# A graph-attention block on one core: another order of folds and shifts in the first chunk, four tiles of it lifted by GpSimd, half the last chunk's masks added by VectorE

## What was changed

Chunk 0: the eight fold tasks that close chunks 0 and 1 stand earlier among VectorE's lifts, the two turns and spreads stand at earlier tiles of TensorE, values are projected ahead of the source scores, and tiles 25, 27, 29 and 31 are bent by ScalarE and lifted by GpSimd. Chunk 3: the masks of eight of the sixteen pairs are loaded as pens and added by VectorE, which lifts these tiles into two PSUM banks and adds the mask on the way out. The last four tiles of chunk 3 are multiplied left halves first, then right halves.

```diff
@@ constants
+    LAST_TILES = 4
+    JOINED = CHUNKS - 1
+    HAND_PAIRS = (2, 4, 6, 8, 10, 12, 14, 15)
     POOL_TILES = {
-        0: (),
+        0: (25, 27, 29, 31),
         1: tuple(t for t in range(TILES) if t % 2 == 1),
         2: tuple(t for t in range(TILES) if t % 2 == 1),
-        3: tuple(t for t in range(TILES) if t % 5 in (2, 4)),
+        3: tuple(t for t in range(TILES) if t // 2 not in HAND_PAIRS and (t % 2 == 1 or t % 8 == 6)),
     }
+    USES_HELD = 4
+    USES = TASKS + chunk_tasks(JOINED, HAND_PAIRS)
@@ def pen_place(n):
-        if n == IN_FIRST - 1:
-            return 7
-        if n < IN_FIRST:
-            return (0, 1, 4)[n % 3]
+        if n < IN_BACK:
+            return (0, 1, 4)[(n - IN_BACK) % 3]
         if n < IN_NEXT:
-            return (0, 1, 5, 6)[n % 4]
+            return (4, 0, 1, 7)[(n - IN_BACK) % USES_HELD]
@@ sync (DMA issue)
             def load_pens(n):
-                c, j = TASKS[n]
+                c, j = USES[n]
...
+            n = load_many_pens(IN_FIRST - n)
             sp.wait_ge(x1_ready, GROUPS)
...
+            n = load_many_pens(IN_NEXT - n)
             for i in range(2):
                 sp.wait_ge(x1_out[i], 16 * GROUPS // 2)
             load_x1(0)
-            n = load_many_pens(IN_NEXT - n)
...
             load_x1(4)
+            n = load_many_pens(min(3, len(USES) - n))
             write_rows(3)
             load_x1(5)
+            n = load_many_pens(len(USES) - n)
@@ gpsimd
             def lift(c, t):
                 pool.wait_ge(bent, lifts_by("pool", c, t))
-                pool.wait_ge(shift_kept, c)
+                pool.wait_ge(shift_kept, c + 1)
...
-                    if c > 0:
-                        for t in range(0 if j == 0 else 2 * j + 2, min(2 * j + 4, TILES)):
-                            if t in POOL_TILES[c]:
-                                lift(c, t)
-                    add_mask(c, j)
+                    for t in range(0 if j == 0 else 2 * j + 2, min(2 * j + 4, TILES)):
+                        if t in POOL_TILES[c]:
+                            lift(c, t)
+                    if c < JOINED or j not in HAND_PAIRS:
+                        add_mask(c, j)
@@ tensor
-            def attend(c, t):
+            def attend(c, t, sides=(0, 1)):
...
-                for b in range(2):
+                for b in sides:
                     mm = nc.tensor.matmul(ps[:, bank + b, :], values[:, t, :],
...
-                mm.then_inc(probs_used, 1)
+                mm.then_inc(probs_used if 1 in sides else left_attended, 1)
...
-                    attend(c, t)
+                    if c == JOINED and t >= TILES - LAST_TILES:
+                        attend(c, t, (0,))
+                    else:
+                        attend(c, t)
                     if c == 0:
                         if t == 3:
                             turn_rows(GROUPS - 1)
                         if t == 4:
+                            project_values(GROUPS - 1)
+                        if t == 8:
                             project_src(GROUPS - 1)
-                        if t == 5:
-                            project_values(GROUPS - 1)
+                        if t == 10:
+                            pe.wait_ge(src_ready, GROUPS)
+                            turn_nearest(0, 1)
                         if t == 12:
-                            pe.wait_ge(values_ready, GROUPS)
-                            pe.wait_ge(dst_ready, GROUPS)
-                            turn_nearest(0, 1)
-                        if t == 13:
                             spread_least(1)
-                        if t == 27:
+                        if t == 23:
                             pe.wait_ge(shift_made, 2)
                             turn_nearest(1, 2)
-                        if t == 28:
+                        if t == 25:
                             spread_least(2)
...
+            for t in range(TILES - LAST_TILES, TILES):
+                attend(JOINED, t, (1,))
             turn_attended(GROUPS - 2)
@@ scalar
             def exponent(c, t):
-                act.wait_ge(mask_added[t // 2], 16 * (c + 1))
+                if c == JOINED and t // 2 in HAND_PAIRS:
+                    act.wait_ge(hand_masked, 2 * HAND_PAIRS.index(t // 2) + t % 2 + 1)
+                else:
+                    act.wait_ge(mask_added[t // 2], 16 * (c + 1))
...
             def copy_attended(i):
-                act.wait_ge(probs_used, (i // 2 + 1) * TILES)
+                if i == GROUPS - 2:
+                    act.wait_ge(left_attended, LAST_TILES)
+                else:
+                    act.wait_ge(probs_used, (i // 2 + 1) * TILES)
...
                         if t == 9:
+                            keep_values(GROUPS - 1)
+                        if t == 10:
                             keep_src(GROUPS - 1)
-                            keep_values(GROUPS - 1)
+                        if t == 11:
+                            for early in POOL_TILES[0]:
+                                bend(0, early)
...
                         if t == 28:
-                            act.wait_ge(nearest_taken, 2 * IN_FIRST)
+                            act.wait_ge(nearest_taken, 2 * IN_NEXT)
@@ vector: lift
+                by_hand = c == JOINED and t // 2 in HAND_PAIRS
+                if by_hand:
+                    dve.wait_ge(sumT_ready, GROUPS + 6)
...
                 nc.vector.scalar_tensor_tensor(
-                    halves(score_tile(t)), halves(slope_src[:, c * CHUNK:(c + 1) * CHUNK]), slope_dst[:, t:t + 1],
+                    ps[:, 0:2, :] if by_hand else halves(score_tile(t)),
+                    halves(slope_src[:, c * CHUNK:(c + 1) * CHUNK]), slope_dst[:, t:t + 1],
                     first_shift if early else shift, ALU.min, ALU.add).then_inc(lifted_vector, 1)
@@ vector: make_shift, its last step now also for c == 0
-                if c > 0:
-                    dve.wait_ge(shift_made, c + 2)
-                    nc.vector.tensor_tensor(base_rows[:, c % 2, :, :], shift,
...
+                dve.wait_ge(shift_made, c + 2)
+                nc.vector.tensor_tensor(base_rows[:, c % 2, :, :], shift,
...
@@ vector: order of the first chunk
             for t in (14, 15):
                 lift(0, t)
-            for _ in range(2):
-                take_both(n)
-                n += 1
-            for t in range(16, 20):
+            for i in range(2):
+                take_both(n + i)
+            for t in (16, 17):
                 lift(0, t)
             keep_dst(GROUPS - 1)
-            for _ in range(2):
-                take_both(n)
-                n += 1
-            for t in range(20, EARLY):
+            for i in range(2, 4):
+                take_both(n + i)
+            for t in (18, 19):
                 lift(0, t)
-                if t in (21, 22):
-                    find_least(1, t - 21)
+            for b in range(2):
+                find_least(1, b)
+            take_both(n + 4)
+            for t in (20, 21):
+                lift(0, t)
+            take_both(n + 5)
             dve.wait_ge(sumT_ready, GROUPS)
...
             make_shift(0, 1)
-            dve.wait_ge(shift_made, 2)
+            for t in (22, 23):
+                lift(0, t)
             nc.vector.tensor_tensor(first_shift, first_shift, shift, ALU.subtract).then_inc(shift_change, 1)
-            for t in range(EARLY, 28):
+            for i in range(6, 8):
+                take_both(n + i)
+            n += len(FIRST_TASKS + NEXT_TASKS)
+            for t in (24, 26):
                 lift(0, t)
-            for _ in NEXT_TASKS:
-                take_both(n)
-                n += 1
-            for t in range(28, TILES):
+            for b in range(2):
+                find_least(2, b)
+            for t in (28, 30):
                 lift(0, t)
-                if t in (29, 30):
-                    find_least(2, t - 29)
             make_shift(1, 2)
@@ vector: the last chunk
+            def add_pen(t):
+                n = len(TASKS) + HAND_PAIRS.index(t // 2)
+                dve.wait_ge(pens_in[pen_place(n)], 16 * use_of_place(n))
+                dve.wait_ge(lifted_vector, lifts_by("vector", JOINED, t))
+                nc.vector.scalar_tensor_tensor(halves(score_tile(t)), halves(pen_places[pen_place(n)][:, t % 2, :]), 1.0,
+                                               ps[:, 0:2, :], ALU.mult, ALU.add).then_inc(hand_masked, 1)
...
                     if t not in POOL_TILES[c]:
                         lift(c, t)
+                    if c == JOINED and t // 2 in HAND_PAIRS:
+                        add_pen(t)
```

More of the change, by code:

```diff
@@ L70, in build @@
     FAR = 3.0e38
+    JOINED = CHUNKS - 1
+    HAND_PAIRS = (2, 4, 6, 8, 10, 12, 14, 15)
     POOL_TILES = {
-        0: (),
+        0: (25, 27, 29, 31),
         1: tuple(t for t in range(TILES) if t % 2 == 1),
         2: tuple(t for t in range(TILES) if t % 2 == 1),
-        3: tuple(t for t in range(TILES) if t % 5 in (2, 4)),
```

(89 more changed lines are left out.)

## The computation

```python
def layer0(x, evals, evecs, t):                    # evecs = adj, 4096 x 4096
    x_spec = jnp.einsum('nk,nc->kc', evecs, x)     # x: 4096 x 128
    coefs = jnp.exp(-evals * jnp.clip(t[0], 1e-08, None))[:, None]
    return jnp.einsum('nk,kc->nc', evecs, coefs * x_spec)

def layer1(x, adj, W, a):
    Wh = x @ W
    e = leaky_relu((Wh @ a[:128])[:, None] + (Wh @ a[128:])[None, :], 0.2)
    mask = (adj > 0) | jnp.eye(4096, dtype=bool)
    return softmax(jnp.where(mask, e, -9e15), axis=1) @ Wh

x = layernorm(x + layer0(x, evals, adj, t))
x = layernorm(x + layer1(x, adj, W, a))
```

## Where the time went without the edit

| what | before |
|---|---|
| median of 3 runs | 832.5 us (828.24 to 836.45) |
| the profiled execution, its own time | 830.96 us |
| its span in the profile | 829.2 us |
| TensorE (PE) busy | 754.2 us, 91% |
| VectorE (DVE) busy | 667.0 us, 80% |
| ScalarE (ACT) busy | 604.9 us, 73% |
| GpSimd (POOL) busy | 401.6 us, 48% |
| DMA mean rate | 297 GB/s |

### Profiler output for the unedited kernel

One profiled execution on the slowest core, in us unless ns is written; L12 is line 12 of the kernel. 1 busy time (PEld: TensorE's weight loads), 2 busy tenths in 40 slices (PEclk: granted clock), 3 DMA queues, 4 the chain that ended last, 5 costly groups with the idle time before them and its releaser, 6 DMA issues.

```text
span 829.2 us, 11105 instructions
## 1 busy us (share of the span) xinstructions
PE 754.2 (91%) x3374; PEld 521.3 (63%) x3374; DVE 667.0 (80%) x904; ACT 604.9 (73%) x900; POOL 401.6 (48%) x421
## 2 busy tenths in 40 slices
PE   4999999999999999999999999997478787689994
PEld 4788888888888888878787755443233432244441
DVE  5999999998765868698999799887779949999702
ACT  5788888877787878777777668785268874777674
POOL 1000000005564656578777779411595756589900
PEclk9999999999999999999999999999779999989997
DMA  8999999996888989889899939995599998899993
GB/s 330 417 414 416 416 416 417 416 410 238 264 300 284 325 259 335 270 309 329 289 352 300 303 100 271 280 255 139 143 288 297 297 302 250 222 267 287 287 285 91
DMA packets 100230, 246.07 MB, mean 297 GB/s; under 512 B 5810, under 2 KB 59220, under 8 KB 83796
## 3 DMA queue, kind: packets, MB, share of 16 engines
q1 hardware_dynamic: 90624, 178.28, 59.9%
q0 software_dynamic: 9216, 67.11, 29.7%
q10 hardware_dynamic: 340, 0.08, 0.0%
HBM read 174.15 MB, written 20.97 MB: 235 GB/s over the span
## 4 chain that ended last, share of the span: by engine, by line
PE 49%; DMA 12%; DVE 11%; POOL 11%; issue 11%; ACT 4%; SPq 1%; DVEq 0%; POOLq 0%; ACTq 0%
PE ps L563 21%; PE ps L605 12%; PE ps L701 7%; PE ps L732 5%; DMA late_rows<-mask_dram 5%; DMA mask_dram<-mask 3%; DMA pens<-mask_dram 3%; DVE nearest L1147 3%; POOL mask L492 3%; POOL turned L489 3%; DVE ps L1154 2%; POOL work L522 2%; POOL work L515 1%; DVE late_rows L1096 1%; DVE adjT_low L997 1%
## 5 line engine op out<-in xcount | busy, mean ns | idle before, releaser
L489 POOL TENSOR_SCALAR turned<-adjT_high 128x512 f32<-128x512 f32 x112 | 83.1, 742 | 267.0 <-ACT adjT_high L914 254.7
L997 DVE TENSOR_TENSOR adjT_low<-ps,adjT_high 128x512 fp32r<-128x512 f32 x224 | 149.1, 683 | 51.5 <-ACT adjT_high L914 50.9
L914 ACT ACTIVATE adjT_high<-ps 128x512 fp32r<-128x512 f32 x224 | 131.4, 597 | 55.0 <-PE ps L701 53.0
L997 DVE TENSOR_TENSOR split_low<-work,split_high 128x1024 fp32r<-128x1024 f32 x128 | 156.1, 1225 | 17.2 <-ACT split_high L800 6.3
L800 ACT ACTIVATE split_high<-work 128x1024 fp32r<-128x1024 f32 x128 | 135.4, 1062 | 34.5 <-PE ps L563 26.8
L701 PE MATMUL ps<-ident,work 128*128 128x128 f32 x1024 | 152.9, 272 | 0.0
L701 PEld LDWEIGHTS ps<-ident,work 128*128 128x128 f32 x1024 | 126.6, 140 | 41.7 <-issue 15.8
L732 PE MATMUL ps<-work,values 128*128 128x512 f32 x256 | 119.5, 615 | 27.7 <-ACT work L890 27.5
L732 PE MATMUL ps<-late_rows,values 128*128 128x512 f32 x256 | 116.4, 611 | 7.6 <-ACT late_rows L890 7.6
L492 POOL TENSOR_SCALAR mask<-turned 128x512 int8<-128x512 f32 x128 | 110.8, 866 | 10.6
L605 PE MATMUL ps<-adjT_high,split_high 128*128 128x512 f32 x224 | 107.1, 478 | 4.5 <-DVE adjT_low L997 4.4
(11 more groups left out here) (116 smaller groups left out, 1187.1 us busy)
## 6 DMA issues: line engine op xcount, KB each, us to landing
work<-in_adj SPq DMA_DIRECT2D x64, 1024.0 KB, 11.8
work<-in_adj SPq DMA_DIRECT2D x32, 2048.0 KB, 9.2
work<-mask_dram POOLq DMA_DIRECT2D x32, 1024.0 KB, 10.3
late_rows<-mask_dram POOLq DMA_DIRECT2D x32, 1024.0 KB, 10.3
mask_dram<-mask SPq DMA_DIRECT2D x64, 256.0 KB, 7.1
pens<-mask_dram SPq DMA_DIRECT2D x27, 256.0 KB, 4.0
turned_pens<-mask_dram SPq DMA_DIRECT2D x27, 256.0 KB, 3.9
nearest_pens<-mask_dram SPq DMA_DIRECT2D x10, 256.0 KB, 6.4
```

What stands on the lines that cost most here:

```text
L489: nc.gpsimd.tensor_scalar(clipped, turned_part(g, k), TINY, 0.0, ALU.min, ALU.max)\
L914: nc.scalar.activation(part[:, k % 4, :], ps[:, k % 4, :], ACT.Copy)\
L997: return nc.vector.tensor_tensor(low, whole, high.bitcast(fp32), ALU.subtract)
```

## A guess before measuring

The prediction took the seam between chunks 0 and 1, where TensorE starves, as the bound. It summed 10 us from the earlier shift, 2 from DMA relief and 1 from halved tiles to 13 us: 819 us, range 806 to 833.

## Measured

Slower: a run takes 3.7% more time than it did.

| what | after |
|---|---|
| median of 3 runs | 864.01 us (863.1 to 864.31) |
| ratio to before | 1.0371, 95% interval 1.0322 to 1.0421: slower |
| the profiled execution, its own time | 864.31 us |
| its span in the profile | 862.6 us |
| TensorE busy | 761.3 us, 88% |

A forecast was written before the change was run, and what follows sets the result against it.

The forecast's parts named there:

- VectorE's 47 us are under TensorE's 54 us, so the last chunk loses nothing: Last chunk: VectorE's 16 tiles of two operations plus 5 lifts, 47 us, stay under TensorE's 54 us.
- the rival: Strongest way to slower, 845 us: chunk 0 starves TensorE, hand-masked tiles pace the last chunk; slower by over 1% 0.14.
- the window from 738.8 to 760: Read as last chunk: TensorE already solid, 50 records in 21.2 us, so relieving the DMA gives little.
- The other half of that rival: Chunk 0: VectorE's folds ahead of lifts and GpSimd's 3.184 us lifts ahead of mask adds starve TensorE; within the 845 us.
- Chunk 1's shift is made about 11 us earlier: Seam of chunks 0 and 1: earlier folds, spread from tile 28 to 25, fewer VectorE lifts bring the shift 11 us forward.
- 10 of 11 us would have reached the end: Of the shift's 11 us at the seam of chunks 0 and 1, most, 10 us, was expected to reach the end.
- The last tiles by halves: End of the last chunk: halved last tiles hide one copy, about 1 us.
- The DMA relief: Last chunk: relieving the DMA is worth 2 us at most, as TensorE is already solid there.

## Review

### Why the prediction was wrong

**The main cause of the 31 us.** In the last chunk TensorE stood 22.8 us before the turn behind tile 12 (`turn_attended`, which transposes the second half of chunk 2's sums). That turn waits for a finishing step of VectorE (`finish_attention`: chunk 2's first half of the rows taken out of PSUM). VectorE's program has that step behind all its last-chunk tiles, and the hand masks, the masks of eight pairs that VectorE adds, kept it at work on those to 813.65. Moving that one step up, behind tile 13, took the stand away and the time from 864.01 to 850.34 us. The hand masks alone on the old kernel gave 866.65 us, and the whole change without them 839.67 us, against some 833 before. The Trainium skill, page PSUM — Partial Sum Buffer, section Engine vs sequencer instructions, calls the queues of ScalarE, VectorE and GpSimd strict FIFO and says that matmuls start in program order; the trace agrees: the turn held 19 tiles of matmuls behind it, and 76 records followed in one piece of 34.18 us.

**"VectorE's 47 us are under TensorE's 54 us, so the last chunk loses nothing": this is the step that failed.** The 47 us were about right: 46.8 us from 766.89 to 813.65 for 35 of the 37 operations, and 2.5 us for two lifts before. The comparison was of the wrong thing. A sum of busy time shows whether an engine can keep up on average; it shows neither when the work can start nor what stands behind it. Before, VectorE had 24 us of lifts there and was ready 3.5 us before its input; after, the same step came 43.5 us later (813.87 in place of 770.34). Everything needed was in the program: the turn's wait, and the finishing loop below the chunk loop.

**The late start of those 47 us was seen, but priced only in the rival.** The hand-masked tiles are built in the two PSUM banks that hold chunk 2's sums, so VectorE idled 19.8 us until ScalarE had copied these out. The forecast itself read the window from 738.8 to 760, where TensorE is solid, as the last chunk; it holds chunk 2's last tiles, and chunk 3's first product came at 759.18 in the kernel before. So the banks could not be free at the window's start. (In chunk 3 TensorE was nearly solid as well, 9.57 us of 800 to 810, so what the forecast drew from the window stands.) The late start also feeds the main stand: without the 19.8 us the same work would have ended at about 794 (an estimate, 813.65 less 19.80). TensorE would then have stood some 3 us if it came to the turn at 792.3 as here, and some 11 if at 784, as fast as before, in place of 22.8. So the stand took both, the step's place and the late start; only the step's place was tested, since no run frees the banks earlier. Eight later pairs in place of the early ones, with both finishing steps moved, gave 840.1 us against 849.4, though VectorE still idled 15.8 us. So the prediction's rival for a slower end, put at 845 us (hand-masked tiles, waiting for chunk 2's sums to leave PSUM, pace the last chunk), named a true cause, but took it for the pace of the chunk and did not see the step that it would hold back. The other half of that rival, TensorE starved in chunk 0, is not seen: from TensorE's first turn to chunk 1's shift the time stayed as it was.

**"Chunk 1's shift is made about 11 us earlier": it came no earlier.** From TensorE's first turn of the stage to that shift, 68.8 us became 68.9. The spread stepped from behind tile 28 to behind tile 25, which gains time only if tile 25 stays where it was. But the same change put all eight folds ahead of tile 24's lift, which went from 554.19 to 575.95; the spread stepped three tiles up, and the tiles it stands behind moved down. The four lifts given away (5.1 us) were used up besides: two lifts and two folds that ran beside GpSimd's lifts took 4.58 and 5.00 us in place of 2.5 and 2.7, and VectorE stood 4.39 us for a pen. With nothing gained at the shift, whether 10 of 11 us would have reached the end stays untested.

**A cost that was not seen at all: about 5 us ahead of the stage.** A new numbering of the pen buffers made one load wait for the fold just ahead of it; it held the DMA issue queue, the mask writes behind it and in the end TensorE, whose attention stage began at 524.07 in place of 519.48. The traces with the new numbering have that start at 524.1 to 526.8, those with the old one at 519.5 to 521.6. Without hand masks the kernel took 832.9 us with the old numbering and 839.67 with the new one.

**The small terms.** The last tiles by halves were put at 1 us; from the last product to the end the trace has 12.2 us in place of 12.6 (single executions). The DMA relief (mean rate 278 in place of 297 GB/s) was put at 2 us at most and can't be seen beside the stand.

**The account.** From the moment chunk 3's shift is kept to the end, the traces have 119.1 us in place of 87.6, 31.5 more. In the trace of the kernel after they lie in two places: 22.8 us are the stand before the turn, and 8.4 us came before it, since TensorE took 31.2 us from chunk 3's first product to the end of tile 12 in place of 22.8, with short waits for exponentiated tiles (the longest 2.5 us). With the stand gone, other waits came up behind it, so the experiments divide the 31.5 another way: 16.7 went with the first finishing step moved, 3.0 with the second and 4.1 with the later pairs; 6.2 more went only with the hand masks themselves (it seems by VectorE's 2.75 us a hand-masked tile against TensorE's 1.8 after its late start, but no run isolates either), and 1.5 stayed without any. These are differences of single traces, and the 3.0 for the second step did not show in the time. The stage's start, some 5 us later, came on top; what chunks 1 and 2 take varies by up to 10 us between single executions, so the traces' terms and the medians' (13.7 us for the first step, about none for the second, 9.3 for the later pairs, 5 to 7 for the buffer numbering) agree in rough size only.

### What to carry to other kernels

Before work is added to an in-order engine, list the steps that stand behind it in its program and who waits for each, and ask when the work can start; the busy sum comes second. When a wait is moved up by some tiles, check that those tiles have not moved down in the same change. Where one queue issues both buffer reloads and writes, a reload that waits for a recent reader holds the writes too: let it reuse the buffer that came free longest ago.

### What the runs showed of the hardware

VectorE and GpSimd exclude each other for some instructions. Instructions of both in order of time, from the kernel after (a row with x2 spans two instructions):

```profile
562.55 4.58 DVE L1138 SCALAR_TENSOR_TENSOR late_rows<-slope_src,slope_dst,turned 128x1024 f32<-128x1024 f32 x2
562.79 3.26 POOL L526 TENSOR_TENSOR late_rows<-base_rows,late_rows 128x1024 f32<-128x1024 f32 x1 [5.54 <-DVE base_rows L1172]
...
568.05 2.63 POOL L526 TENSOR_TENSOR late_rows<-base_rows,late_rows 128x1024 f32<-128x1024 f32 x1
...
568.19 5.00 DVE L1189 SCALAR_TENSOR_TENSOR nearest<-pens,minus_dst,nearest 128x1024 f32<-128x1024 int8 x2
```

GpSimd's first lift begins 0.24 us after VectorE's first; VectorE's second then has to wait for GpSimd's end at 566.05, and the pair takes 4.58 us, not 2.5. GpSimd's second lift begins 0.14 us before a fold; the two folds, 2.70 us alone, end at 573.19, 2.51 us after GpSimd's end at 570.68. Both forms read two operands from SBUF. The lifts of the last chunk, whose second operand is in PSUM, kept their 1.28 to 1.29 us while GpSimd lifted. The Trainium skill, page SBUF — State Buffer, section Who interferes with whom, says that a VectorE instruction with two SBUF inputs contends with a GpSimd instruction that reads SBUF, calls the shared ports an exclusive lock, and says that issue order decides who blocks. The trace agrees for GpSimd's lifts in front: the two VectorE pairs lost 2.1 and 2.3 us.
